# Where the key/value products stand in TensorE's order in the first stage, and two sets of buffers for their operands

### What is the reference?

```python
xn = _layernorm(x, axis=-1)                         # x: (6250, 256)
x = x + gnn0(xn, src, dst) + mix0(xn)               # the change lies in mix0
x = x + ffn0(_layernorm(x))
...                                                 # a second layer of the same kind

# mix0: 8 heads of 64
qkv = jnp.einsum('bnd,ed->bne', x, w_qkv)
q, k, v = jnp.split(qkv, 3, axis=-1)
k = instance_norm(k)                                # over each head's 64 columns
v = instance_norm(v)
dots = jnp.einsum('bhnd,bhne->bhde', k, v)          # summed over all 6250 rows
out = jnp.einsum('bhnd,bhde->bhne', q, dots) / N
return jnp.einsum('bne,de->bnd', out, w_out) + b_out
```

### What was edited?

TensorE's order within pair k becomes: tile 0, the turns, tile 1, then the dots of pair k - 1. Before it was: tile 0, the dots of pair k - 1, tile 1, the turns. `kc` and `vc` get a second set, in the space of a tile that is first used in the next stage; the set goes by k % 2, and the waits on the dots count one pair further back. `vr`, the squares and the PSUM banks stay single for each u.

```diff
-        kc = wide[:, 3840:4864].rearrange("p (u d) -> p u d", u=2)
-        vc = wide[:, 4864:5888].rearrange("p (u d) -> p u d", u=2)
+        spare = hot_flat[0:T, 0:4096].bitcast(F32)
+        kc = [wide[:, 3840:4864].rearrange("p (u d) -> p u d", u=2), spare[:, 0:1024].rearrange("p (u d) -> p u d", u=2)]
+        vc = [wide[:, 4864:5888].rearrange("p (u d) -> p u d", u=2), spare[:, 1024:2048].rearrange("p (u d) -> p u d", u=2)]
...
                 def scale_values(i):
-                    wait(pool, a_dots, 2 * i)
+                    wait(pool, a_dots, 2 * i - 2)
...
-                    wait(act, a_dots, t - 1)
-                    act.copy(kc[:, u, :], ps[2 * u][0:T, :]).then_inc(a_k, 1)
+                    wait(act, a_dots, t - 3)
+                    act.copy(kc[i % 2][:, u, :], ps[2 * u][0:T, :]).then_inc(a_k, 1)
...
-                    wait(dve, a_dots, 2 * i)
+                    wait(dve, a_dots, 2 * i - 2)
...
                 for k in range(PAIRS):
                     keys_values(k, 0)
+                    for p in turn_at.get(k, ()):
+                        turn(p)
+                    keys_values(k, 1)
                     if k:
                         dots(k - 1)
-                    keys_values(k, 1)
-                    for p in turn_at.get(k, ()):
-                        turn(p)
```

More of the change, by code:

```diff
@@ L113, in gps_kernel @@
             .rearrange("p (u c d) -> p u c d", u=2, c=CH)
-        hot = sb("hot", [P, 2, CH, T], F16)
+        hot_flat = sb("hot", [P, 2 * CH * T], F16)
+        hot = hot_flat[:, :].rearrange("p (u c d) -> p u c d", u=2, c=CH)
         big = kT_all[:, 0:2 * CH * T].rearrange("p (u c d) -> p u c d", u=2, c=CH)
@@ L511, in scale_values @@
                     pool.wait_ge(a_root, ROOT_STEPS * (i + 1))
-                    wait(pool, a_dots, 2 * i)
+                    wait(pool, a_dots, 2 * i - 2)
                     pool.wait_ge(a_k, 4 * i + 4)
-                    pool.tensor_tensor(vc[:, 1, :].rearrange("p (h d) -> p h d", d=HD0),
+                    pool.tensor_tensor(vc[i % 2][:, 1, :].rearrange("p (h d) -> p h d", d=HD0),
                                        vr[1].rearrange("p (h d) -> p h d", d=HD0),
@@ L645, in deviations @@
                             dve.wait_ge(a_k, 4 * i + 2 * u + 2)
-                            dve.tensor_tensor(vc[:, u, :].rearrange("p (h d) -> p h d", d=HD0),
+                            dve.tensor_tensor(vc[i % 2][:, u, :].rearrange("p (h d) -> p h d", d=HD0),
                                               vr[u].rearrange("p (h d) -> p h d", d=HD0),
@@ L823, in dots @@
                         for q in range(4):
-                            last = pe.matmul(ps[6][:, q * P:q * P + P], vc[:, u, q * P:q * P + P],
-                                             kc[:, u, q * P:q * P + P], start=False, stop=False,
+                            last = pe.matmul(ps[6][:, q * P:q * P + P], vc[i % 2][:, u, q * P:q * P + P],
+                                             kc[i % 2][:, u, q * P:q * P + P], start=False, stop=False,
                                              skip_group_check=True)
```

### What does the profiler show before the change?

How to read it: one execution, slowest core, us unless ns; L and a number is a source line. 1 busy time by engine, 2 the same in 40 slices (tenths; PEclk the granted TensorE clock), 3 DMA queues, 4 the chain that set the end, 5 groups by cost and what they waited for, 6 DMA issues and landing times. The chain is left out here.

```text
span 3709.3 us, 50808 instructions
## 1 busy us (share of the span) xinstructions
PE 3231.3 (87%) x14540; PEld 2633.0 (71%) x14540; DVE 2369.0 (64%) x5951; ACT 1273.4 (34%) x3021; POOL 2112.9 (57%) x2088
## 2 busy tenths in 40 slices
PE   4888599999999999999996658888888888888888
PEld 2444378888888888888886547677777776767777
DVE  5656555656565656565633467787777877778774
ACT  2453133333333333333332123334343433333332
POOL 1224375656565656565611376777777767676760
PEclk7989799999999999999997579999999998989999
DMA  4334333333333333333312133333333333333330
GB/s 140 95 82 162 108 108 101 111 100 111 100 111 99 112 99 112 100 111 100 112 39 91 46 100 84 90 97 93 96 94 94 97 89 92 91 89 95 91 91 9
DMA packets 221171, 356.30 MB, mean 96 GB/s; under 512 B 48496, under 2 KB 163130, under 8 KB 221111
## 3 DMA queue, kind: packets, MB, share of 16 engines
q0 software_dynamic: 86400, 236.97, 23.1%
q1 hardware_dynamic: 132201, 116.06, 10.6%
q10 hardware_dynamic: 2510, 2.56, 0.2%
HBM read 304.20 MB, written 51.25 MB: 96 GB/s over the span
## 5 line engine op out<-in xcount | busy, mean ns | idle before, releaser
L1609 POOL DMA_INDIRECT ring<-htab,idx x900 | 1011.8, 1124 | 268.1 <-issue 267.8
L397 POOL DMA_INDIRECT ring<-xtab,idx x900 | 944.8, 1050 | 272.8 <-issue 272.1
L1313 ACT ACTIVATE h<-ps,bn 128x250 f32<-128x250 f32 x800 | 401.0, 555 | 931.1 <-PE ps L1118 746.3
L1939 PE MATMUL ps<-ring,kT_all 128*125 128x257 f32 x1800 | 435.9, 404 | 48.0 <-DVE kT_all L2174 48.0
L1939 PEld LDWEIGHTS ps<-ring,kT_all 128*125 128x125 f32 x1800 | 358.8, 201 | 120.3 <-DVE kT_all L2174 58.2
L2088 ACT ACTIVATE h<-ps,cols 128x250 f32<-128x250 f32 x400 | 160.6, 467 | 788.3 <-PE ps L1983 787.7
L2002 PE MATMUL ps<-W,h 128*125 128x256 f32 x1600 | 412.3, 407 | 6.5 <-ACT h L2088 6.5
L1983 PE MATMUL ps<-uT,W 128*128 128x250 f32 x1600 | 403.7, 401 | 0.0
L1118 PE MATMUL ps<-h,W 128*128 128x250 f32 x1600 | 372.6, 375 | 18.6 <-ACT h L1313 18.6
L1246 PE MATMUL ps<-Wo,h 128*125 128x256 f32 x1600 | 380.4, 381 | 3.7 <-ACT h L1313 1.2
L1118 PE MATMUL ps<-uT,W 128*128 128x250 f32 x1600 | 379.1, 379 | 1.8 <-ACT h L1313 1.8
(11 more groups left out here) (324 smaller groups left out, 4182.2 us busy)
## 6 DMA issues: line engine op xcount, KB each, us to landing
ring<-xtab,idx POOLq DMA_INDIRECT x900
ring<-htab,idx POOLq DMA_INDIRECT x900, 2.8
htab<-hrow SPq DMA_DIRECT2D x25, 252.0 KB
xtab<-Wo SPq DMA_DIRECT2D x25, 250.0 KB
nslow_d<-zeros SPq DMA_DIRECT2D x25, 250.0 KB
base<-nslow_d SPq DMA_DIRECT2D x25, 250.0 KB
xin<-in_x SPq DMA_DIRECT2D x25, 250.0 KB
xT<-xnT_d SPq DMA_DIRECT2D x25, 250.0 KB, 3.2
```

What stands on the lines that cost most here:

```text
L397: pool.indirect_dma_start(ring16[:, u, c, 0:2 * D], None, xtab, bass.IndirectOffsetOnAxis(ap=idx[:, u, c:c + 1], axis=0)).then_inc(b_rows[ ...
L1313: act.activation(target[:, m, :], ps[bank][:, m * D:m * D + TP], ACT.Relu, bias=bn[:, layer, 1, 2 * e + m:2 * e + m + 1], scale=bn[:, laye ...
L1609: pool.indirect_dma_start(ring[:, u, c, :], None, htab, bass.IndirectOffsetOnAxis(ap=idx[:, u, c:c + 1], axis=0)).then_inc(c_rows[u], 16)
L1939: last = pe.matmul(ps[u][0:T, 0:D + 1], big[:, u, c, :], ring[:, u, c, 0:D + 1], start=(c == 0), stop=(c == CH - 1))
```

### What were the times without the change?

| what | value |
|---|---|
| median of 3 runs | 3694.82 us (3692.46 to 3697.9) |
| the profiled execution: time, span | 3711.07 us, 3709.3 us |
| PE busy in the span | 3231.3 us (87%) |
| DVE, POOL, ACT busy | 2369.0, 2112.9, 1273.4 us |
| pairs 0 to 24 of the first stage, by the timeline | 60.9 us to 389.8 us |
| dots (line 824), time PE was idle just before them, 0 to 520 us | 54.9 us |

### What was expected?

The prediction took TensorE to bound the first stage's pairs; 18 us (one turn) plus 20 us (two turns) minus 30 us (after the last turn) made about +10 us, 3705 us, range 3686 to 3722 us.

### Did it help?

The kernel now needs 0.61% more time.

The changed kernel took 3725.35 us (median of six runs; 3718.97 to 3726.53) where the kernel before took 3696.36 us on the same chips (six runs; 3692.46 to 3708.32): a ratio of 1.0061, 95% interval 1.0047 to 1.0075, or 22.5 us on 3696.36. The changed kernel is slower, by less than 1%.

The account below looks back on a forecast made before the run.

Parts of the forecast that it names:

- The waits before the dots vanish: First stage, TensorE: the 2.10 us wait for VectorE's scaled values before the dots goes everywhere once they stand behind tile 1.
- A turn behind tile 0 exposes a chain on ScalarE of 3.65 us: TensorE waits at the turn through 1.44 us to the last copy, 0.62 for it, 1.00 to the second normalizing, 0.59 for it.
- The pairs with one turn grow by 1.5 us each, 18 us: First stage, 12 pairs: a wait of 3.65 us replaces one of 2.10 us, some 18 us in all.
- The wait of 2.10 us that was to be replaced: TensorE's wait before the dots for VectorE's scaled values, within a pair of 13.1 us.
- The pairs with two turns grow by 5 us each, 20 us: Four pairs: normalizing two more tiles (2.0 us) and the wait for shifts (1.97 us or longer) are exposed, 20 us.
- The pairs behind the last turn, from pair 17 on, give back 30 us: 8 pairs fall from 13.1 to about 9.2 us, losing 2.54 us of waiting and perhaps keeping faster matmuls, some 30 us.
- Later stages do not move: Stages behind the first should keep their times; no gain or loss was counted there.
- the term for the pairs with turns: First stage: 18 us for the 12 pairs with one turn and 20 us for the four with two.
- The other side that the forecast named: Fuller clock in one stretch of matmuls: pairs with turns cost 15 us, tail gives 30 back, 3680 us; faster 0.23.

### Why was the prediction right in its direction and short in its size?

The change forecast as slower was slower: 22.5 us by the ratio of 1.0061, where about 10 us were forecast (3705 us, 3686 to 3722). On the 3694.82 us that the forecast started from, the ratio gives 3717 us, inside that range; the median itself, 3725.35 us, taken beside a before of 3696.36 us, lies 3 us above it. The forecast's own terms, 18 + 20 - 30, make 8 us, which it rounded up to 10.

**The main cause** is that the turns were put ahead of tile 1. TensorE then stands still until ScalarE has squared and copied tile 0 and only then normalized the rows to be turned: 77.3 us of waits before the turns in the changed kernel (43.6 us in the 12 pairs with one turn, and 33.7 us in the four pairs with two, where ScalarE itself waits for VectorE's shifts), 4.8 us in the kernel before. The other move, the dots behind tile 1, is a gain that does not make up for it. With the turns' move alone (dots left between the tiles) the kernel took 3777.61 us beside 3701.04; with the dots' move alone it took 3640.02 us; with the whole change kept but the rows normalized before tile 0 is squared, 3656.75 us, both beside the same 3701.04 us. Giving `kc` and `vc` two sets and nothing else made no difference (ratio 1.0001).

Step by step:

- *The waits before the dots vanish.* Right: they fell from 54.9 to 4.4 us, and 4.19 us of what is left stand before the last dots of the stage, behind the last tile, where this stage has no matmul left to cover them.
- *A turn behind tile 0 exposes a chain on ScalarE of 3.65 us.* Right: the wait was 3.63 us in each of the 12 pairs with one turn. The Trainium skill, "TensorE: Matmul & The Clock Gate", in "Step-by-step: what each phase is for", says that matmuls stay in program order and only weight loads are pulled ahead. The trace agrees: in pair 12 of the changed kernel tile 1's rows were loaded with those of tile 0 and ScalarE had emptied its banks by 255.71 us, and TensorE still waited from 258.84 to 262.47 us at the turn.
- *The pairs with one turn grow by 1.5 us each, 18 us.* Too small: from 12.41 to 14.96 us on average, 30.6 us. The wait of 2.10 us that was to be replaced stood in most of these pairs but was near 0.5 us in three, 1.72 us on average, so waiting alone grew by 22.9 us. The other 7.7 us are matmuls at the lower clock.
- *The pairs with two turns grow by 5 us each, 20 us.* Too small: 26.4 us. Waits grew by 20.5 us, from 13.2 to 33.7 us (the longest of a pair is 6.61 us in three pairs and 10.31 us in pair 1, each for the late shifts), and 5.9 us are slower matmuls.
- *The pairs behind the last turn, from pair 17 on, give back 30 us.* Right in size: 33.3 us (111.00 to 77.75), 21.4 us of it less waiting (25.8 to 4.4 us) and the rest a better clock, 0.98 for 0.88.
- *Later stages do not move.* Right as far as the traces show it: 22.7 us late at the end of the stage, 21.7 us late some 1,700 us further on.

The step that failed is the term for the pairs with turns, 38 us where 57.0 us were measured. It added the longer waits at unchanged matmul times. The mean granted clock over these pairs, 1 to 16, fell from 0.90 to 0.82, and slower matmuls are some 13.6 us of the 19 us missed (7.7 + 5.9); most of the rest comes from the wait of 2.10 us before the dots, read from one pair and taken for all. The other side that the forecast named, a fuller clock in those pairs because their matmuls run in one stretch, did not come: one wait of 3.63 us stood in the middle of each pair with one turn, and with that wait taken away those pairs fell to 9.22 us. The Trainium skill, "TensorE: Matmul & The Clock Gate", in "The HAM clock gate", puts it thus: "the default state is throttled, and activity releases the throttle." The trace agrees: in the changed kernel the mean granted clock was 0.82 over pairs 1 to 16 with their long waits, and 0.98 from pair 17 on, with next to none.

What stays open: the 7.7 and 5.9 us are what is left when the waits are taken off; no run measured the clock by itself.

### What carries over to other kernels?

Moving work on one engine is two questions: what the moved piece no longer waits for, and what the piece now in front of it waits for. Follow the second through the other engine's list in program order, since that list was written for the old order; here a line moved on ScalarE, so that the rows are normalized before tile 0 is squared, took the changed kernel from a ratio of 1.0061 to one of 0.9894, from slower to faster than before. Where a change bundles several moves, price each alone: moving the dots behind tile 1 gained 56 us, moving the turns ahead of it lost 79 us.

### What did the runs show of the hardware that was not expected?

A wait on TensorE cost more than its length. With the rows normalized before tile 0 is squared, the 12 waits of 3.63 us before a single turn were gone, TensorE's order was the same, and those pairs fell from 14.96 to 9.22 us on average, 5.74 us for a wait of 3.63 us: the matmuls behind the wait had run at the lower level for a part of the time (tile 1 in 4.55 to 6.04 us instead of 3.60). Waits of 2.10 us were also followed by slow matmuls in most pairs of the kernel before (4.91 us for tile 1 in pair 15), but not in all: at 273.05 us the dots behind such a wait took 2.03 us and tile 1 3.60 us.

With the dots' move alone, a queue that had been hidden came to the path once: the load of the last pair's rows stood behind four stores that held the queue for 10.48 us, it started 2.5 us after TensorE had begun pair 23, the last but one, and TensorE waited 2.28 us for it. In the changed kernel the same load, behind four stores of 9.47 us, started 6.3 us before TensorE began pair 23, and TensorE did not wait for it.
